# Second attention: rotation of the queries finished on the query side, key products in 64-row tiles

### What is the reference?

```python
def _rope(x, pos):
    half = r // 2
    cos, sin = (jnp.cos(ang), jnp.sin(ang))
    x1, x2 = (x[..., :half], x[..., half:])
    return jnp.concatenate([x1 * cos - x2 * sin, x1 * sin + x2 * cos], axis=-1)
kv_c = kv @ w_kv_comp
qc = q @ w_q_down
q_nope = (qc @ w_q_up).reshape(b, lq, H, HD)
q_rope = _rope((qc @ w_q_rope).reshape(b, lq, H, R), jnp.arange(lq)[None, :, None])
k_rope = _rope(kv_c @ w_k_rope, jnp.arange(lk)[None, :])          # one for all heads
scores = (jnp.einsum('bqhd,bkhd->bhqk', q_nope, k_nope) + jnp.einsum('bqhr,bkr->bhqk', q_rope, k_rope)) * scale
good = (k_idx <= q_seg) & (k_idx >= q_seg - LOOKBACK)
attn = jax.nn.softmax(jnp.where(good[:, None, :, :], scores, neg), axis=-1)
out = jnp.einsum('bhqk,bkhd->bqhd', attn, v).reshape(b, lq, H * HD)
return out @ w_out
```

### Which lines change?

The rotation is now completed on the query side. The rotary projection's columns are laid out anew, so that one operation of a group (`rotate`) multiplies both halves of the features by cosine and sine into `turned`, and a new `join` subtracts and adds the halves: two operations over 128x128 per group. Groups 0 and 2 are joined on VectorE, 1 and 3 on GpSimd. The products take the two halves of the features in turn; each has 64 rows, the two row tiles of a product go to two PSUM banks, and the key tensor `krbd` is filled accordingly. The number of products and of their columns stays. The order of TensorE's list changes. The weights `w_q_rope` come in 16 DMAs in place of one. The stores of `xn` count on one semaphore in place of four.

```diff
-CW = 19
+CW = 34
...
-        rot = sb("rot", [P, 4, 2, 2, P])
+        turned = sb("turned", [P, 2, 2, 2, P])
+        rot = sb("rot", [P, 4, 2, P])
...
-            sp.dma_start(wr[:].rearrange("c q r -> c (q r)"), io["L1_xattn_w_q_rope"]).then_inc(c_w, 16)
+            for k in range(16):
+                g, t, a, h = k // 8 * 2, k // 4 % 2, k // 2 % 2, k % 2
+                r0 = half * (2 * t + a)
+                h0 = RD * (4 * (g + t) + a) + half * h
+                sp.dma_start(wr[:, 2 * g + (h + a) % 2:2 * g + 4:2, r0:r0 + half],
+                             io["L1_xattn_w_q_rope"].rearrange("c (s r) -> c s r", r=2 * RD)[:, h0 // (2 * RD):h0 // (2 * RD) + 2, h0 % (2 * RD):h0 % (2 * RD) + half]).then_inc(c_w, 16)
...
             for w, op in enumerate((ALU.add, ALU.subtract)):
-                for a in range(2):
-                    r = slice(RD * a, RD * a + RD)
-                    nc.gpsimd.tensor_tensor(krbd[r, w, :, a, :], krp[w][r, 0], krp[w][r, 1], op).then_inc(sC["kr_mul"], 1)
-                    pool.wait_ge(sC["kr_mul"], 6 + 2 * w + a)
+                for a in range(4):
+                    r = slice(RD // 2 * a, RD // 2 * (a + 1))
+                    nc.gpsimd.tensor_tensor(krbd[r, w, :, a % 2, :], krp[w][r, 0], krp[w][r, 1], op).then_inc(sC["kr_mul"], 1)
+            pool.wait_ge(sC["kr_mul"], 13)
...
+                def join(g):
+                    wait(pool, sC["turned"], 4 * (n + 1) + g + 1)
+                    wait(pool, sC["s_ps"], 2 * n + 1 + g // 2)
+                    for b, op in enumerate((ALU.subtract, ALU.add)):
+                        last = nc.gpsimd.tensor_tensor(rot[:, g, b], turned[:, g % 2, 0, b], turned[:, g % 2, 1, 1 - b], op)
+                    last.then_inc(sC["rot_pool"], 1)
+
                 if live(i, u):
                     norm(n, 1)
                 if live(i, u + 1):
+                    join(1)
                     sub(n + 1, 0)
+                    join(3)
                     norm(n + 1, 0)
                     sub(n + 1, 1)
...
                 def rotate(g):
                     b, j = tile_at(i, u + 1)
                     wait(dve, sC["rope_ps"], 4 * (n + 1) + g + 1)
+                    if g % 2:
+                        wait(dve, sC["rot_pool"], 2 * (n + 1) + g // 2)
+                    nc.vector.tensor_tensor(turned[:, g % 2], bcast(ROPE[g % 2].rearrange("p (h q) -> p h q", h=2), 1, 2),
+                                            bcast(trig[:, :, bass.ds(P * j, P)], 2, 2), ALU.mult).then_inc(sC["turned"], 1)
+
+                def join(g):
+                    wait(dve, sC["turned"], 4 * (n + 1) + g + 1)
                     wait(dve, sC["s_ps"], 2 * n + 1 + g // 2)
-                    nc.vector.tensor_tensor(rot[:, g], bcast(ROPE[g % 2].rearrange("p (h q) -> p h q", h=2), 1, 2),
-                                            bcast(trig[:, :, bass.ds(P * j, P)], 2, 2), ALU.mult).then_inc(sC["rot_ready"], 1)
+                    for b, op in enumerate((ALU.subtract, ALU.add)):
+                        last = nc.vector.tensor_tensor(rot[:, g, b], turned[:, g % 2, 0, b], turned[:, g % 2, 1, 1 - b], op)
+                    last.then_inc(sC["rot_dve"], 1)
...
                 if live(i, u + 1):
                     rotate(0)
+                    join(0)
...
                     rotate(2)
+                    join(2)
                     mask(0)
                     rotate(3)
...
                 def rope(g):
-                    wait(pe, sC["rot_ready"], 4 * (n + 1) + g + 1)
-                    for q in range(2):
-                        for w in range(2):
-                            last = nc.tensor.matmul(ps[:, g, 2 * LK * q:2 * LK * (q + 1)], rot[:, g, w, q, :],
-                                                    krbd[:, w, v].rearrange("p a k -> p (a k)"),
-                                                    start=False, stop=q == 1 and w == 1, skip_group_check=True)
+                    wait(pe, sC["rot_pool" if g % 2 else "rot_dve"], 2 * (n + 1) + g // 2 + 1)
+                    c = g // 2 * 2
+                    at_k = 2 * LK * (g % 2)
+                    for b in range(2):
+                        for t in range(2):
+                            r = slice(RD * t, RD * t + RD)
+                            last = nc.tensor.matmul(ps[:, c + t, at_k:at_k + 2 * LK], rot[r, g, b, :], krbd[r, b, v].rearrange("p a k -> p (a k)"),
+                                                    start=False, stop=b == 1, skip_group_check=True)
                     if g % 2:
                         last.then_inc(sC["s_ps"], 1)
...
                 if live(i, u + 1):
+                    project(1)
                     wait(pe, sC["qlo"], n + 2)
                     nope(0)
-                    project(1)
                     nope(1)
                     rope(0)
                     project(2)
                     rope(1)
-                    nope(2)
                 if live(i, u):
                     transpose_weights(1)
                 if live(i, u + 1):
                     project(3)
+                    nope(2)
                     nope(3)
-                    rope(2)
                 if live(i, u + 2):
                     transpose_tile(i, u + 2)
                 if live(i, u + 1):
+                    rope(2)
                     rope(3)
+                if live(i, u + 2):
+                    latents(i, u + 2)
                 if live(i, u):
...
                     apply_weights(0)
-                if live(i, u + 2):
-                    latents(i, u + 2)
-                if live(i, u):
                     last = apply_weights(1)
                     last.then_inc(sC["out_ps"], 1)
```

More of the change, by code:

```diff
@@ L330, in build @@
             "tok_ready route_ready weights weights_in tp_ps tp_sb l_ps h_sb staged l_sb y_ready v_ps v_sb v_done vsum_zero o_ps x2_ready stats aggr").split()}
-        stored = [sem(f"b_stored{r}") for r in range(RING)]
+        stored = sem("b_stored")
         gathered = [sem(f"b_gathered{s}") for s in range(NSTR)]
@@ L335, in build @@
             "const_hi const_lo vw_lo lo_done qlo kvc_ps kvc_sb kn_ps kn_sb v_ps v_sb a_ps a_sb kr_ps kr_sb kr_mul vw_ps "
-            "vw_sb zero rstd xn_ready xT_ps xT_sb qc_ps qc_sb rope_ps rot_ready s_ps mask_done max_done sub_done exp_done "
+            "vw_sb zero rstd xn_ready xT_ps xT_sb qc_ps qc_sb rope_ps turned rot_dve rot_pool s_ps mask_done max_done sub_done exp_done "
             "sum_done rsum_done norm_done pta_ps ptb_ps pta_ev ptb_ev out_ps x_ready stats").split()}
@@ L422, in store @@
                 sp.wait_ge(sB["xn_ready"], n + 1)
-                sp.dma_start(io["xn_dram"][P * (TPB * b + j):P * (TPB * b + j + 1), :], xng[:, n, :]).then_inc(stored[n % RING], 16)
+                sp.dma_start(io["xn_dram"][P * (TPB * b + j):P * (TPB * b + j + 1), :], xng[:, n, :]).then_inc(stored, 16)
             for n in range(NT - 2):
@@ L511, in _ @@
             for w, op in enumerate((ALU.add, ALU.subtract)):
-                for a in range(2):
-                    r = slice(RD * a, RD * a + RD)
-                    nc.gpsimd.tensor_tensor(krbd[r, w, :, a, :], krp[w][r, 0], krp[w][r, 1], op).then_inc(sC["kr_mul"], 1)
-                    pool.wait_ge(sC["kr_mul"], 6 + 2 * w + a)
+                for a in range(4):
+                    r = slice(RD // 2 * a, RD // 2 * (a + 1))
+                    nc.gpsimd.tensor_tensor(krbd[r, w, :, a % 2, :], krp[w][r, 0], krp[w][r, 1], op).then_inc(sC["kr_mul"], 1)
+            pool.wait_ge(sC["kr_mul"], 13)
             pool.wait_ge(sB["weights"], 1)
-            for r in range(RING):
-                pool.wait_ge(stored[r], 16 * NT // RING)
+            pool.wait_ge(stored, 16 * NT)
             for k in range(TOP):
@@ L1073, in _ @@
             pay = payload[:].rearrange("p (k t) v c -> p k t v c", k=TOP)
-            for r in range(RING):
-                dve.wait_ge(stored[r], 16 * NT // RING)
+            dve.wait_ge(stored, 16 * NT)
             for g in range(4):
@@ L1712, in transpose_tile @@
                 wait(pe, sC["xn_ready"], m + 1)
-                wait(pe, sC["rot_ready"], 4 * m - 1)
+                wait(pe, sC["turned"], 4 * m - 1)
                 for k in range(DK):
@@ L1752, in project @@
                 def project(g):
-                    wait(pe, sC["rot_ready"], 4 * (n + 1) + g - 1)
+                    wait(pe, sC["turned"], 4 * (n + 1) + g - 1)
                     if g == 1:
```

### What did one profiled run look like?

The page is one execution under the profiler, slowest core; times in us unless marked ns, Lnnn a source line. Parts: engine busy times, 40 slices in busy tenths (PEclk is TensorE's granted clock), DMA queues, the critical chain, the costliest instruction groups (busy, mean ns, idle before and its releaser), DMA issues.

```text
span 667.2 us, 12890 instructions
## 1 busy us (share of the span) xinstructions
PE 625.3 (94%) x4480; PEld 568.4 (85%) x4480; DVE 482.1 (72%) x1246; ACT 265.6 (40%) x778; POOL 228.2 (34%) x276
## 2 busy tenths in 40 slices
PE   7489999999979999999789999999999987999996
PEld 7378989867869999998579999999999976888885
DVE  3867777764644776665777777877887776888885
ACT  1146556556425555555412323233232322232322
POOL 0522121223542333330353454345444452221211
PEclk9689999998699999999689999999999998999999
DMA  7990000030021111121200000000000000000000
GB/s 234 348 243 2 1 1 2 1 125 18 0 95 41 49 49 49 49 46 42 90 1 1 1 1 1 1 1 1 1 2 1 1 1 0 18 24 26 17 25 25
DMA packets 24245, 27.30 MB, mean 41 GB/s; under 512 B 4851, under 2 KB 22325, under 8 KB 23925
## 3 DMA queue, kind: packets, MB, share of 16 engines
q1 hardware_dynamic: 20197, 19.26, 9.7%
q0 software_dynamic: 1872, 5.11, 2.8%
q10 hardware_dynamic: 2112, 2.10, 1.0%
HBM read 22.27 MB, written 4.19 MB: 40 GB/s over the span
## 4 chain that ended last, share of the span: by engine, by line
PE 82%; DVE 8%; issue 3%; DMA 3%; POOL 2%; ACT 0%; SPq 0%; POOLq 0%; ACTq 0%; DVEq 0%
PE ps L1844 12%; PE ps L1661 11%; PE ps L1770 10%; PE ps L1748 9%; PE ps L1483 5%; PE ps L1668 5%; PE ps L1757 4%; PE ps L1763 4%; PE ps L1524 2%; PE ps L1441 2%; PE ps L1616 2%; PE ps L1473 2%; PE ps L1738 2%; DMA x<-in_x 1%; PE ps L1649 1%
## 5 line engine op out<-in xcount | busy, mean ns | idle before, releaser
L1770 PE MATMUL ps<-krbd,rot 128*128 128x154 f32 x512 | 79.8, 300 | 0.0
L1661 PE MATMUL ps<-work,b 128*128 128x128 f32 x624 | 74.0, 279 | 0.0
L1770 PEld LDWEIGHTS ps<-krbd,rot 128*128 128x128 f32 x512 | 73.0, 195 | 0.2 <-DVE rot L1224 0.2
L1661 PEld LDWEIGHTS ps<-work,b 128*128 128x128 f32 x624 | 72.8, 195 | 0.2
L533 POOL DMA_INDIRECT lg_all<-xn_dram,tok_i x39 | 39.2, 1006 | 73.9 <-PE ps L1649 58.3
L747 ACT ACTIVATE work<-ps,bst 128x128 f32<-128x128 f32 x156 | 48.9, 364 | 26.1 <-PE ps L1661 26.1
L561 POOL TENSOR_TENSOR pc<-pc,pmax 128x616 f32<-128x616 f32 x32 | 38.9, 1217 | 57.4 <-DVE pmax L1236 57.4
L557 POOL TENSOR_TENSOR pc<-pc,psm 128x616 f32<-128x616 f32 x32 | 39.8, 1243 | 43.8 <-DVE psm L1244 43.7
L1748 PE MATMUL ps<-vw_hi,pcT_hi 128*128 128x256 f32 (+1 forms) x160 | 48.6, 304 | 0.0
L1748 PE MATMUL ps<-vw_lo,pcT_hi 128*128 128x256 f32 (+1 forms) x160 | 45.9, 287 | 0.0
L1748 PE MATMUL ps<-vw_hi,pcT_lo 128*128 128x256 f32 (+1 forms) x160 | 45.7, 285 | 0.0
(11 more groups left out here) (266 smaller groups left out, 1564.6 us busy)
## 6 DMA issues: line engine op xcount, KB each, us to landing
w<-in_L_ffn_w SPq DMA_DIRECT2D x6, 1024.0 KB
x<-in_x ACTq DMA_DIRECT2D x4, 512.0 KB, 10.3
xn_dram<-xng SPq DMA_DIRECT2D x16, 128.0 KB, 1.8
we<-in_L_ffn_We SPq DMA_DIRECT2D x2, 1024.0 KB, 6.6
out<-y SPq DMA_DIRECT2D x16, 128.0 KB, 1.7
trig<-in_c_trig SPq DMA_DIRECT2D x1, 1024.0 KB, 10.6
b<-in_L_xattn_w_out SPq DMA_DIRECT2D x1, 1024.0 KB, 11.6
b<-in_L_ffn_b SPq DMA_DIRECT2D x1, 1024.0 KB, 4.6
```

Source lines behind the costliest of these rows:

```text
L1661: last = nc.tensor.matmul(ps[:, 3 * l + s, P * m:P * m + P], stage[:, s, l, k, P * m:P * m + P], (hx, h1)[l][:, s, k, :], start=k == 0, st ...
L1770: last = nc.tensor.matmul(ps[:, g, 2 * LK * q:2 * LK * (q + 1)], rot[:, g, w, q, :], krbd[:, w, v].rearrange("p a k -> p (a k)"), start=Fa ...
```

### What were the times without the change?

| what | value |
|---|---|
| median of 3 runs | 670.52 us (668.27 to 672.88) |
| the profiled execution, its time | 668.98 us |
| the profiled execution, its span | 667.2 us |
| mean granted TensorE clock | 0.951 of full speed |
| busy over the span: PE / DVE / ACT / POOL | 94% / 72% / 40% / 34% |
| chain that ended last: PE / DVE / POOL | 82% / 8% / 2% |
| 440 to 480 us (second attention), busy of 40.00 us: PE / DVE / ACT / POOL | 40.00 / 31.83 / 12.98 / 18.69 us, clock 1.00 |

### What was expected?

The prediction took a loop through VectorE, GpSimd and TensorE as the bound: 8.6 us mask to addition plus 5.45 to the next mask, period 14.05, about 1.05 more; over 15 periods +16 us, so 686 us, range 672 to 697.

### What happened to the run time?

The kernel now needs 4.2% more time.

The changed kernel takes 697.11 us (median of 4 runs, 696.84 to 702.17), the kernel before 669.77 us beside it. The ratio is 1.042, 95% interval 1.038 to 1.046: 27 us slower. The forecast was 686 us, slower, within 672 to 697; the time lies 0.1 us above that range.

The account below looks back on a forecast made before the run.

Parts of the forecast that it names:

- What TensorE gained: Second attention, four groups of rotary key products per tile: 0.6 us each in place of 1.05, 1.7 us less per tile.
- the ring: Second attention, mask through GpSimd, TensorE and the residual addition to the next mask: period 14.05 us, where it was 12.97.
- 0.36 us to spare per tile: VectorE in the second attention before the change: nearly as tight as TensorE, idle only 0.36 us before the second mask.
- 1.05 us more per tile: Second attention: the new period is 14.05 us, about 1.05 more, which over 15 full periods gives +16 us.
- the ends of the pipeline: Outside the 15 full periods: no time was added; setup and the smaller loads were taken as off the path.
- 4.0 us, and stays: Second attention, old end of group 3 (435.97) to the residual addition (439.98): 4.0 us, unchanged by the change.
- 5.45, and join 1 ends about level with this: Residual addition to next mask: VectorE's 4.47 us becomes 5.45 with joins 0 and 2; GpSimd's join 1 ends about level.
- The rival that fell: Joins overlap with what waits anyway, TensorE stays the limit and keeps 1.7 us per tile: 645 us; faster by over 1%, chance 0.14.

### Why the prediction had the direction right and its range just missed the time

**The main cause.** The kernel is slower because the new joins, the sums and differences that finish the rotation on VectorE and GpSimd, stand in a loop through the engines that was already nearly as long as TensorE's work for a tile, and not beside it. VectorE's mask and maximum release GpSimd's subtraction; GpSimd's list then holds join 3 (the join of group 3); TensorE's last rotary group waits for it, then the weights are applied, and VectorE adds the result to x before it may rotate the next tile, whose groups need joins 0, 1 and 2 before the next mask. With the joins left out and all else of the change kept, but for two more buffers, the kernel took 666.7 us in place of 697.1: the joins cost 30 us. Saving TensorE work could not pay for that, since TensorE then waits: 1.21 us and 0.90 us per tile for GpSimd's joins. The period of a tile went from 12.97 to 14.53 us.

**What TensorE gained was real.** The prediction took 0.6 us for a group of eight 64-row instructions in place of 1.05, and 1.7 us less per tile (its own terms give 1.8). One group took 0.72 us (463.45 to 464.17), two groups back to back 1.32. So a group saves 0.33 us and a tile 1.3. Of this 0.95 us was left where TensorE is full before and after: without the joins and with the latents in their old place a tile took 12.06 us, before the change 13.01 (means of two periods). Most of the rest went ahead of the groups: from the start of the work just before a group to the group's own start it took 0.24, 0.64 and 0.32 us ahead of 64-row groups, and 0.14, 0.44 and 0.22 us for the same work ahead of full-height ones.

The Trainium skill, page TensorE: Matmul & The Clock Gate, section Part 3: Packing small matmuls — row/col tiling, says that products in different row groups of the array run concurrently and gives a speed-up of 3.07 for four such tiles; this trace agrees that two overlap, but shows only 1.05/0.72 = 1.46 for two.

**The direction and the ring: right.** The prediction's argument was that VectorE had only 0.36 us to spare per tile and that join 3 queues on GpSimd behind the subtraction. With join 3 ahead of the subtraction, and the next tile's latent projection back between the two halves of the weights, the kernel took 688.8 us, 8 us less than the changed one, at a period of 13.9 us, and its group 3 started 3.22 us after the mask in place of 3.81. So the queueing is shown, and so is its price of 0.6 us per tile. TensorE's new order costs nothing by itself while TensorE is full: the kernel before with that order took 669.8 us against 668.4.

**Where 11 us were missed.** The forecast was 1.05 us more per tile over 15 periods, 16 us (14.05 less 12.97 is 1.08, which changes nothing). Three of its terms failed: two stretches of the ring were too short, and the ends of the pipeline were put at nothing. TensorE's first instruction behind group 3 in the kernel before, on which the first of them turns:

```profile
435.70 0.38 PE L1748 MATMUL ps<-vw_hi,pcT_hi 128*128 128x256 f32 x1
```

- From the end of group 3 to the addition, "4.0 us, and stays". It was 4.32 (464.17 to 468.49). The stretch did stay, but it had been measured short: the 4.0 was counted from the end that the chain of waits gives to the group, 435.97, and TensorE's next instruction in the kernel before begins 0.27 us ahead of that end, which makes 4.28 to the addition at 439.98. With group 3 at 0.72 in place of 0.6 and join 3 done 0.2 us sooner than forecast (it took 0.87 us, not 0.95), mask to addition came to 8.85 us, not 8.6.
- From the addition to the mask, "5.45, and join 1 ends about level with this". VectorE was indeed done after 5.47 us (459.43 less 453.96), and join 1, behind the normalisation on GpSimd, even earlier, at 458.74. But the mask needs the products of group 1, and these come behind join 1: they started at 458.80 and ran 0.79 us, so VectorE idled 0.21 us. The prediction had left this step out. It was 5.68 us. Both together are 0.48 us a tile, 7 us in all.
- The ends of the pipeline were not counted. The first addition comes 4.4 us later and the part after the last one is 0.5 us longer, so 5 us lie outside the 15 periods. Of these 0.9 us came before the second attention and varies from run to run; 3.5 us are the filling of the pipeline, and with the joins left out 3.0 of them were gone (31.7 us in place of 34.8, before the change 31.3).

16 + 7 + 5 is 28; the two profiled executions differ by 27.8 us, the medians by 27.

**The rival that fell.** The prediction's way to a faster kernel was 645 us, if the joins overlapped with what waits anyway and TensorE stayed the limit. TensorE did not stay the limit. Even without any join the same kernel took 666.7 us, since the latents had been moved ahead of the weights and waited 0.6 us for ScalarE; with them moved back it took 657.1 us. So the tiles could be worth 11 us here, if the rotation could be finished for nothing.

### What carries over to other kernels?

An engine that is 100% busy is not the only limit if the ring through the others is nearly as long; before a saving on it is counted, add up the ring (from one release to the same release of the next tile) with the new work in it, in the order of each engine's list. When an engine gets slack, every item of its list that waits for another engine must be looked at again: an early latents product that was free on a full TensorE cost about 10 us on one with slack (666.7 against 657.1). Count a ring's terms from start to start of instructions, not to the ends that a chain gives.

### What did the runs show of the hardware that was not expected?

TensorE's clock fell inside a stage that otherwise ran at full clock. With join 3 first and the latents waiting, TensorE stood idle 1.23, 0.34 and 1.40 us within one tile, and then had a granted clock of 0.53 for 3.4 us (near the 1.2 GHz level; the rest at 2.4 GHz). An application product that starts every 0.12 us at full clock started every 0.21 us there. From the latents to the addition it took 5.82 us (458.66 to 464.48) where the changed kernel took 4.32. A period with such a fall took 16.9 us and one without it 15.36, so 1.5 of the 2.4 us over the changed kernel's 14.53 are the clock.

Idle gaps of this length do not bring the fall every time. In the tile that was added at 430.67 TensorE idled 1.21, 0.33 and 1.40 us and the clock stayed at 1.00; in the next one it idled 1.22, 0.33 and 1.40 us and the clock fell. Even the changed kernel, with 1.21 and 0.90 us in every tile, had one fall: the period from 410.03 to 424.90 had a granted clock of 0.89 and took 14.87 us. In its last period the clock fell too, at an idle gap of 3.12 us. What decides between two equal tiles these traces do not show.

VectorE's join of two SBUF tensors slowed down beside GpSimd: 0.49 us alone, and with all joins on VectorE 0.65, 0.79 and 1.01 us, where it overlapped a GpSimd operation by 0.30, 0.44 and 0.67 us. Each time it ended 0.34 or 0.35 us after the GpSimd operation did. The Trainium skill, page SBUF — State Buffer, section SBUF: two separate sides, says that a VectorE operation with two SBUF inputs and a GpSimd operation that reads SBUF exclude each other, and that the later one waits for the whole of the other. By that rule the join at 447.15 would have waited for 0.67 us, until the subtraction's end at 447.82. The trace agrees in kind, since the join's end follows GpSimd's end at one distance; it grew by 0.52 us, and in each of the three cases by about 0.15 us less than the overlap. Operations of VectorE that read PSUM beside the same subtraction kept their times: 0.68 us for the rotation in this run, 0.55 us for the low part of the weights (L1270) in the changed kernel.
